# The double norm: both factors from one variance, the squares on GpSimd

### What does this kernel compute?

```python
def _layernorm(x, axis=-1, eps=1e-05):
    m = jnp.mean(x, axis=axis, keepdims=True)
    v = jnp.var(x, axis=axis, keepdims=True)
    return (x - m) / jnp.sqrt(v + eps)

def _L1_ffn_ref(x, ln1_w, ln2_w, wq, wk, wv, wo, router_w, w1, w2, w3):
    EPS_RMS = 1e-06
    def _rmsnorm(v, w):
        return v * jax.lax.rsqrt(jnp.mean(v * v, axis=-1, keepdims=True) + EPS_RMS) * w
    h = _rmsnorm(x, ln1_w)
    ...                      # softmax attention on h, added to x, then experts

h = h + _L0_attn_ref(_layernorm(h), ...)
h = h + _L0_ffn_ref(_layernorm(h), ...)
h = h + _L1_attn_ref(_layernorm(h), ...)
h = h + _L1_ffn_ref(_layernorm(h), ...)
```

### Which lines change?

It acts on the call n4. Behind the centring matmul VectorE copies the centred tile out of PSUM into a ring of four SBUF tiles, GpSimd squares it from there, and both multiplications of VectorE read the copy. The mean-square tiles are gone. With v the variance, the second factor is made from v directly, 1/sqrt((1 + RMS_EPS) v + LN_EPS RMS_EPS), and it multiplies the centred tile and not the normalised one. ScalarE's second Ln and Exp move from the body after into the tile's own body, so that the pass has one body fewer. Calls without `twice` keep their work.

```diff
-            READY = 2 if twice is not None else 1
+            READY = 1
...
# TensorE
-                                bank_read = s["var_scaled"] if twice is not None else s["logged"]
+                                bank_read = s["rms_logged"] if twice is not None else s["logged"]
...
                             if -1 in stages and layer_norm:
-                                pe.wait_ge(s["normed"].sem, s["normed"].at(t + 2 - RING))
+                                bank_read = s["copied"] if twice is not None else s["normed"]
+                                pe.wait_ge(bank_read.sem, bank_read.at(t + 2 - RING))
...
# ScalarE
-                            if 0 in stages:
+                            if 0 in stages and twice is None:
...
+                            if 1 in stages and twice is not None:
+                                act.wait_ge(s["rms_scaled"].sem, s["rms_scaled"].at(t - 2))
+                                nc.scalar.activation(lg2[:, u, 0:wide(t)], bank[SUM[u]][:, 0:wide(t)], ACT.Ln, bias=both_eps,
+                                                     scale=1.0 + RMS_EPS).then_inc(s["rms_logged"].sem, 1)
                             if 1 in stages:
                                 act.wait_ge(s["logged"].sem, s["logged"].at(t))
-                                rstd_read = s["mean_square"] if twice is not None else s["normed"]
-                                act.wait_ge(rstd_read.sem, rstd_read.at(t - 2))
+                                act.wait_ge(s["normed"].sem, s["normed"].at(t - 2))
                                 nc.scalar.activation(rstd[:, u, 0:wide(t)], lg[:, u, 0:wide(t)], ACT.Exp, scale=-0.5).then_inc(s["scaled"].sem, 1)
-                            if 2 in stages and twice is not None:
-                                ... Ln of ms[:, 1 - u] into lg2, Exp of lg2 into rms, both of tile t - 1
+                            if 1 in stages and twice is not None:
+                                act.wait_ge(s["rms_logged"].sem, s["rms_logged"].at(t))
+                                act.wait_ge(s["rms_normed"].sem, s["rms_normed"].at(t - 2))
+                                nc.scalar.activation(rms[:, u, 0:wide(t)], lg2[:, u, 0:wide(t)], ACT.Exp, scale=-0.5).then_inc(s["rms_scaled"].sem, 1)
...
# GpSimd
+                        def body(t, slot, stages):
+                            u = slot % 2
+                            if 0 in stages:
+                                pool.wait_ge(s["copied"].sem, s["copied"].at(t + 1))
+                                pool.wait_ge(s["summed"].sem, s["summed"].at(t - 1))
+                                got = cent[:, (slot + 1) % 4, 0:wide(t + 1)]
+                                nc.gpsimd.tensor_tensor(sq[:, 1 - u, 0:wide(t + 1)], got, got, ALU.mult).then_inc(s["squared"].sem, 1)
...
# VectorE
+                            if -1 in stages and twice is not None:
+                                dve.wait_ge(s["centred"].sem, s["centred"].at(t + 2))
+                                dve.wait_ge(s["rms_normed"].sem, s["rms_normed"].at(t - 2))
+                                nc.vector.tensor_copy(cent[:, (slot + 2) % 4, 0:wide(t + 2)],
+                                                      bank[(slot + 2) % RING][:, 0:wide(t + 2)]).then_inc(s["copied"].sem, 1)
                             if 1 in stages:
...
+                                if twice is not None:
+                                    first = cent[:, slot % 4, 0:wide(t)]
...
                             if 1 in stages and twice is not None:
-                                ... half_ms = v * rstd, ms = half_ms * rstd
-                            if 2 in stages and twice is not None:
-                                ... twice[:, cols(t - 1)] = keep[:, cols(t - 1)] * rms[:, 1 - u]
+                                dve.wait_ge(s["rms_scaled"].sem, s["rms_scaled"].at(t))
+                                nc.vector.tensor_tensor(twice[:, cols(t)], first, rms[:, u, 0:wide(t)], ALU.mult).then_inc(s["rms_normed"].sem, 1)
```

More of the change, by code:

```diff
@@ L220, in build @@
         banned = sbuf(stack, "banned", [128, BANNED], BF16)
-        eps = sbuf(stack, "eps", [128, 3])
-        ln_eps, rms_eps, att_eps = (eps[:, n:n + 1] for n in range(3))
+        eps = sbuf(stack, "eps", [128, 4])
+        ln_eps, rms_eps, att_eps, both_eps = (eps[:, n:n + 1] for n in range(4))
         late = sbuf(stack, "late", [128, max(NT * 8 * E1, 3 * WIDE)])
@@ L312, in _ @@
                     nc.gpsimd.memset(att_eps, ATT_EPS)
+                    nc.gpsimd.memset(both_eps, LN_EPS * RMS_EPS)
                     nc.gpsimd.memset(b_e3[:, :], 0.0)
@@ L398, in norm_pass @@
             E = E0 if router == 1 else E1
-            READY = 2 if twice is not None else 1
+            READY = 1
             LAST = {0: READY, 1: 5, 2: 3}[router]
-            s = signals(centred=1, squared=1, summed=1, logged=1, scaled=1, normed=1,
-                        var_scaled=1, mean_square=1, rms_logged=1, rms_scaled=1, rms_normed=1, hidden=1,
+            s = signals(centred=1, copied=1, squared=1, summed=1, logged=1, scaled=1, normed=1,
+                        rms_logged=1, rms_scaled=1, rms_normed=1, hidden=1,
                         relued=1, odd_relued=1, scored=1, logits_out=1)
@@ L415, in norm_pass @@
                 if twice is not None:
-                    half_ms = late[:, 0:W]
-                    ms = sbuf(ctx, f"{tag}_ms", [128, 2, W])
+                    cent = sbuf(ctx, f"{tag}_cent", [128, 4, W])
                     lg2 = late[:, W:3 * W].rearrange("p (u w) -> p u w", u=2)
@@ L527, in _ @@
                             nc.gpsimd.memset(logits[:, :, :], 0.0).then_inc(logits_clear, 1)
+                        def body(t, slot, stages):
[6 more added lines that the diff above has]
+                        if twice is not None:
+                            straight(NT, body, LAST, first=-1, unroll=UNROLL)
                     @block.vector
@@ L550, in body @@
                             if 1 in stages and twice is not None:
[L552 to L558, removed]
-                            if 2 in stages and twice is not None:
-                                dve.wait_ge(s["rms_scaled"].sem, s["rms_scaled"].at(t - 1))
-                                dve.wait_ge(s["normed"].sem, s["normed"].at(t - 1))
-                                nc.vector.tensor_tensor(twice[:, cols(t - 1)], keep[:, cols(t - 1)], rms[:, 1 - u, 0:wide(t - 1)], ALU.mult).then_inc(s["rms_normed"].sem, 1)
+                                dve.wait_ge(s["rms_scaled"].sem, s["rms_scaled"].at(t))
+                                nc.vector.tensor_tensor(twice[:, cols(t)], first, rms[:, u, 0:wide(t)], ALU.mult).then_inc(s["rms_normed"].sem, 1)
                             if 3 in stages and router == 1:
```

### What does the profiler show before the change?

How to read it: one execution, slowest core, us unless ns; L and a number is a source line. 1 busy time by engine, 2 the same in 40 slices (tenths; PEclk the granted TensorE clock), 3 DMA queues, 4 the chain that set the end, 5 groups by cost and what they waited for, 6 DMA issues and landing times. The chain is left out here.

```text
span 2526.4 us, 51717 instructions
## 1 busy us (share of the span) xinstructions
PE 2250.3 (89%) x21154; PEld 1155.9 (46%) x21154; DVE 1751.1 (69%) x2174; ACT 1264.0 (50%) x2369; POOL 198.9 (8%) x229
## 2 busy tenths in 40 slices
PE   7979999999998599988885899998849999999999
PEld 3336666666664232225651666665513333333333
DVE  0047777777773646765987888887477777777777
ACT  0165555555555344436347788888523333333333
POOL 0001111111110000000110111110000000000000
PEclk9979999999999799999998999999669999999999
DMA  9000000000000000000000000000010000000000
GB/s 271 0 1 2 2 2 2 2 2 2 2 2 1 1 1 1 1 1 1 3 2 1 2 2 2 2 2 2 1 39 8 5 8 9 9 8 9 5 8 13
DMA packets 12989, 27.62 MB, mean 11 GB/s; under 512 B 7764, under 2 KB 10836, under 8 KB 11604
## 3 DMA queue, kind: packets, MB, share of 16 engines
q1 hardware_dynamic: 8928, 20.65, 2.5%
q10 hardware_dynamic: 3828, 3.67, 0.6%
HBM read 19.53 MB, written 4.78 MB: 10 GB/s over the span
## 5 line engine op out<-in xcount | busy, mean ns | idle before, releaser
L1252 ACT ACTIVATE e_silu<-banks 128x984 f32<-128x984 f32 (+3 forms) x209 | 207.1, 991 | 429.1 <-PE banks L1190 427.4
L1279 DVE TENSOR_TENSOR e_prod<-banks,e_silu 128x984 f32<-128x984 f32 (+3 forms) x209 | 247.1, 1182 | 140.7 <-ACT e_silu L1252 132.2
L823 DVE TENSOR_TENSOR a_sc<-banks,const 128x1168 f32<-128x1168 f32 x128 | 175.5, 1371 | 150.2 <-PE banks L670 150.2
L1283 DVE TENSOR_TENSOR e_hg<-banks,e_prod 128x984 f32<-128x984 f32 (+3 forms) x209 | 247.0, 1182 | 7.2
L1190 PE MATMUL banks<-normed,e_w 64*128 64x492 f32 (+2 forms) x836 | 228.8, 624 | 0.0
L1215 PE MATMUL banks<-e_hg,e_w 128*64 128x492 f32 (+2 forms) x836 | 218.3, 601 | 0.7 <-DVE e_hg L1283 0.7
L1195 PE MATMUL banks<-normed,e_w 64*128 64x492 f32 (+2 forms) x836 | 207.8, 574 | 0.3 <-DVE e_prod L1279 0.3
L1652 ACT ACTIVATE s_pr<-s_pr,s_mx 128x128 f32<-128x128 f32 x512 | 156.7, 393 | 18.4 <-DVE s_mx L1713 18.4
L683 PE MATMUL banks<-a_sc,a_xt 128*64 128x292 f32 x1024 | 155.1, 423 | 0.8 <-ACT a_gs L764 0.8
L747 ACT ACTIVATE a_relu<-banks 128x584 f32<-128x584 f32 x128 | 84.1, 657 | 108.0 <-PE banks L639 105.1
L764 ACT COPY a_gs<-banks 128x584 f32<-128x584 f32 x128 | 83.8, 655 | 96.4 <-PE banks L688 96.4
(11 more groups left out here) (235 smaller groups left out, 4161.5 us busy)
## 6 DMA issues: line engine op xcount, KB each, us to landing
image<-in_x SPq DMA_DIRECT2D x4, 2048.0 KB, 16.6
out_h<-resid SPq DMA_DIRECT2D x18, 246.0 KB, 2.0
resid<-in_txt SPq DMA_DIRECT2D x1, 4096.0 KB, 39.5
spare<-in_const ACTq DMA_DIRECT2D x1, 1417.0 KB
e_w<-in_w SPq DMA_DIRECT2D x4, 340.0 KB, 5.5
w_tok<-in_wtok SPq DMA_DIRECT2D x2, 400.0 KB, 6.2
c_raw_pick<-in_const SPq DMA_DIRECT2D x1, 704.0 KB, 8.2
const<-in_const ACTq DMA_DIRECT2D x1, 701.0 KB
```

The costliest lines, as they stand in the source:

```text
L823: nc.vector.tensor_tensor(sc[:, ring, :, :], psum[:, SCB:SCB + 4, 0:W], table("causal")[:, 0:W].unsqueeze(1).broadcast_to([128, 4, W]), AL ...
L1252: nc.scalar.activation(silu[0:n, :, 0:w], psum[0:n, AB:AB + 2, 0:w], ACT.Silu).then_inc(s["silu"].sem, 1)
L1279: nc.vector.tensor_tensor(prod[0:n, :, 0:w], psum[0:n, BB:BB + 2, 0:w], silu[0:n, :, 0:w], ALU.mult).then_inc(s["product"].sem, 1)
L1283: nc.vector.tensor_tensor(hg[0:n, at % RING, :, 0:w], psum[0:n, SPB:SPB + 2, 0:w], prod[0:n, :, 0:w], ALU.mult).then_inc(s["gated"].sem, 1)
```

### How fast was the old version?

| what | value |
|---|---|
| median of three runs | 2526.44 us (2517.84 to 2536.79) |
| the profiled execution | 2528.22 us, of which the span is 2526.4 us |
| PE (TensorE) busy | 2250.3 us, 89% |
| DVE (VectorE) busy | 1751.1 us, 69% |
| ACT (ScalarE) busy | 1264.0 us, 50% |
| POOL (GpSimd) busy | 198.9 us, 8% |
| granted TensorE clock, mean | 0.955 |
| start of the first centring matmul of n4 | 1312.36 us |
| end of the last multiplication of n4 | 1373.72 us |
| first matmul of the stage behind n4 | 1377.16 us |

### What was predicted before the run?

It took ScalarE to bound n4, at 2.2 us a tile instead of 2.91: 19 tiles x 0.7 us = 13.3 us saved, fill +1.3, drain -1.5, net -13.5 us. The forecast was 2513 us, range 2502 to 2526 us.

### Did it help?

The kernel needs nearly the same time, 0.4% less.

Over 22 runs of each kernel, taken on the same chips, the changed kernel took 2523.64 us (median; 2513.44 to 2530.75) and the kernel before 2533.54 us (2517.84 to 2539.13). The ratio is 0.996, with a 95% interval of 0.9948 to 0.9973: 10 us less, between 7 and 13. The forecast was 13.5 us less and 2513 us. It started from the 2526.44 us of three runs of the kernel before; over the 22 runs that kernel takes 2533.54. So of the 10.6 us between 2513 and the measured 2523.64, 7.1 lie in the starting value and 3.5 are gain that did not come.

A forecast was written before the change was run, and what follows sets the result against it.

The forecast's parts named there:

- ScalarE bounds the double norm before: n4 before the change: ScalarE sets the pace, busy 56.03 of 61.4 us, five activations without a gap, 2.91 us a tile.
- ScalarE would bound it after: n4 after the change: Ln, Ln, Exp, Exp stay on ScalarE, 2.2 us a tile instead of 2.91; other engines stay below.
- The sum: n4, ScalarE's saving over the tiles: 19 tiles x 0.7 us = 13.3 us saved.
- VectorE has three operations at 0.62 us: n4 on VectorE: three operations instead of four, at 47.37/76 = 0.62 us each, 1.9 us a tile.
- the longest loop: n4 across engines: sum, four activations, second product, copy, square, sum three tiles later; 6.0 us, or 2.0 us a tile.
- GpSimd squares a tile in 1.22 us: n4 on GpSimd: squaring 492 columns takes about 1.446 x 492/584 = 1.22 us.
- The contention of GpSimd and VectorE on SBUF: n4, strongest way to end slower: square 3 us, products 0.9, loop about 8.7 or GpSimd 3.3 a tile; about 2534 us.
- The fill +1.3 us: Start of n4: the first tile now passes a copy and a GpSimd square, about +1.3 us.
- the drain -1.5 us: End of n4: the drain is a body shorter, about -1.5 us.
- All of it on the path: n4 and its neighbours: the net -13.5 us is all on the path, as stages before and behind wait for the pass.

### Why the prediction named the right direction and too large a gain

The main cause of the outcome: the double norm lost the work that was meant to go, and the new arrangement of operands gave nearly half of the gain back (6.6 of 14.9 us). With the products reading the SBUF copy while GpSimd squares, the second product of VectorE takes 1.47 us instead of 0.66, the square 1.36 instead of 1.01, and VectorE has no free time: a tile takes 2.55 us. With both products reading the centred tile from PSUM again (the next centring into that bank then waits for the second product), all three are short (0.67, 0.66 and 1.01 us), a tile takes 2.11 us, and the double norm 46.5 us instead of 53.1; before the change it took 61.4.

- **ScalarE bounds the double norm before.** Right: five activations back to back, 2.91 us a tile. After the change it no longer does; it waits 0.31 us in each tile.
- **ScalarE would bound it after, at 2.2 us a tile, Ln and Ln and Exp and Exp at 0.57 and 0.52 us.** The cost of the four was near (2.11 us a tile where nothing else limits it, 0.55 for an Ln and 0.51 for an Exp), but the claim that ScalarE is the limit is the step that failed. The sum took 0.7 us off each of 19 tiles, 13.3 us; from the first Ln to the last, which is 18 tiles, the changed kernel saved 6.2 us (51.27 to 45.11). With the products back on PSUM the same stretch took 38.06 us, 13.2 less, so it is the limit and not the price of the activations that this step had wrong.
- **VectorE has three operations at 0.62 us, 1.9 us a tile, and the longest loop, from one sum over the activations, a product, a copy and a square to a later sum, is 2.0.** Wrong for the operands that the change gives them. I priced the products by the mean of the stage before, where no GpSimd work ran beside them, and took the loop's times from there too. In the changed kernel the copy, the square and the two products run almost one after the other: from the row of one tile, 0.58 us for the copy and 0.58 for the first product until the next start, then the square with the second product waiting behind it until the next copy, 1.39 us, 2.55 together.
- **GpSimd squares a tile in 1.22 us.** It takes 1.01 us alone and 1.36 beside the products; the estimate came from a row with two different inputs, 1.446 us for 584 columns, and lies between the two.
- **The contention of GpSimd and VectorE on SBUF as the way to end slower.** The mechanism was named, but only as a way to end slower, outside the stated range and with wrong sizes: a square of 3 us and products of 0.9. (Its loop of 8.7 us is also a little long: with these sizes the forecast's own terms give 8.4.) The smaller clash that came was left out of the sum. Measured are 1.36 us for the square, and 1.47 for one product while the other and the copy stay at 0.66. That is not enough to make the kernel slower, but enough to move the limit from ScalarE to VectorE and take back 6.6 us of 14.9 (61.4 to 46.5 us without it, to 53.1 with it).
- **The fill +1.3 us, the drain -1.5 us.** The fill cost 0.2 us (4.74 to 4.98 until the first Ln). In the kernel before, the first square was done 2.66 us after the first matmul, but TensorE was still centring and began the first sum only at 3.41 us; the copy and the slower square moved that start to 3.83, so most of the longer way was covered. The drain saved 2.35 us (5.35 to 3.00). Together they saved 2.1 us where 0.2 was forecast. That was luck, and it made the miss in the middle look smaller.
- **All of it on the path.** Right: the next stage starts 3.44 us after the end of the double norm in the kernel before and 3.43 in the changed one, so what the double norm saves the kernel saves. 8.3 us in the traces lies inside the interval of the 22 runs, 7 to 13 us less.

A reader of the profile before could have seen the risk in the diff: the rows name the inputs of each product, and the change replaces a PSUM bank by an SBUF tile in one and keeps SBUF for both inputs of the other, at the moment in which it puts GpSimd to work. The Trainium skill states the rule, in "SBUF — State Buffer", section "Who interferes with whom": a VectorE instruction with two SBUF inputs contends with a GpSimd instruction that reads SBUF, and one with at most one SBUF input outside the two-port modes does not. The traces agree on both halves: in the kernel before, with 40 unrelated products put on GpSimd, the products with two SBUF inputs took 1.28 and 1.47 us and those with one input in PSUM 0.66. The section "Summary: rules for kernel authors" of that page adds that the second one to issue blocks fully until the first finishes. The trace agrees as far as recorded ends allow to judge: in the changed kernel the held product ends 0.53 us after the square, nearly the 0.6 us of a whole product.

Where the gain came from was not what the forecast's prices said either. By them the moved square was the larger part, 0.46 of the 0.7 us a tile. But making both factors from the one variance, with the square left on ScalarE and no copy, already brought the double norm to 54.0 us, 7.4 of the 8.3 us. Moving the square to GpSimd with the copy brought 0.9 us more. Free of the clash, with the products on PSUM, the same move brought 7.5 (53.96 to 46.47).

### What carries over to other kernels?

Before work is moved to GpSimd, list the VectorE instructions that will run beside it and count their SBUF inputs: the f32 products with two waited for GpSimd here and made it wait, so keep one input in PSUM where it already lies there, and do not let them read an SBUF copy because the copy exists. Two pairs of dependent activations were cheaper interleaved (Ln, Ln, Exp, Exp) than one after the other, here 2.6 instead of 2.91 us for the five activations of a tile. When two parts of a change come together, time each alone: here the part that looked small, the arithmetic, carried nearly all of the gain.

### What did the runs show of the hardware?

- An f32 product of 128x492 on VectorE takes 0.65 to 0.67 us, whether it reads two SBUF tiles (0.654 in the changed kernel, 0.664 and 0.671 in the kernel before) or one tile in PSUM and one in SBUF (0.659 and 0.671 with the products put back on PSUM). The copy out of PSUM (0.66 us) buys the product nothing.
- The exclusion works both ways, and the later one is held: the square of GpSimd is 0.35 us longer behind the first product (1.36 against 1.01 us), the second product 0.81 us longer behind the square (1.47 against 0.66). The third square of the changed kernel began 0.19 us ahead of the first product that it met and kept its 1.01 us, and that product took 1.34.
- The recorded duration of an activation is not what it costs. In the run with one variance and the square on ScalarE, the same Ln grew from 0.67 us at the first tile to 1.02 near the last, while the next activation kept starting 0.54 to 0.57 us behind it; in the steady part the engine was never idle. The start-to-start times are nearer to the cost, but slightly short: they add up to 2.58 us a tile, while the recorded ends and VectorE's products advance by 2.60 (2.11 and 2.13 with the square on GpSimd and the products on PSUM).
- The spread of one kernel from run to run, 17 to 21 us, is larger than the effects here. The execution profiled with the products from PSUM took 2525.71 us, the slowest of its six, with the shortest double norm of all; what lies behind the double norm took 12.2 us longer in it than in the profiled execution of the changed kernel. There, in a stretch of 100 us that begins 400 us after the first matmul of the next stage, the granted TensorE clock was 0.50 in that execution and 0.58 in that of the changed kernel, and in the next 100 us 0.95 against 1.00; 0.50 is 1.2 GHz and 1.00 is 2.4. The length of the double norm is read from one trace of each kernel, but its tiles repeat within 0.01 or 0.02 us in the steady part.
